# Two-operand products and comparisons of VectorE become three-operand ones, and an activation of layer 3 stays in PSUM, in a four-layer graph network

**Trace summary.** The page is one execution under the profiler, slowest core; times in us unless marked ns, Lnnn a source line. Parts: engine busy times, 40 slices in busy tenths (PEclk is TensorE's granted clock), DMA queues, the critical chain, the costliest instruction groups (busy, mean ns, idle before and its releaser), DMA issues. The chain is left out here.

```text
span 5067.3 us, 79635 instructions
## 1 busy us (share of the span) xinstructions
PE 3191.9 (63%) x16421; PEld 2473.3 (49%) x16421; DVE 3213.3 (63%) x8034; ACT 1625.9 (32%) x4109; POOL 3586.0 (71%) x3443
## 2 busy tenths in 40 slices
PE   3355555555355555557588888888846666666666
PEld 2255555455233333334478787878734333333333
DVE  8666666666355555558455555555556777777775
ACT  7311111111244444444122222222223343344432
POOL 6677777777677777765677777777543777777773
PEclk9999999999855555555677777777755888888985
DMA  2133333333476766651566666666532555555552
GB/s 54 46 76 76 76 76 74 75 76 76 133 211 207 210 208 209 206 182 38 204 235 231 230 231 235 227 235 226 182 72 65 167 173 170 166 179 173 175 169 74
DMA packets 666451, 775.94 MB, mean 153 GB/s; under 512 B 259392, under 2 KB 529587, under 8 KB 666388
## 3 DMA queue, kind: packets, MB, share of 16 engines
q1 hardware_dynamic: 404340, 454.83, 29.2%
q0 software_dynamic: 111360, 133.32, 11.0%
q10 hardware_dynamic: 150688, 187.09, 10.2%
HBM read 428.34 MB, written 346.54 MB: 153 GB/s over the span
## 5 line engine op out<-in xcount | busy, mean ns | idle before, releaser
L1839 POOL DMA_INDIRECT e_feats<-n_tab,e_idx x808 | 879.9, 1089 | 315.0 <-issue 239.9
L2051 POOL DMA_INDIRECT e_bg<-b_tab,e_idx x808 | 832.9, 1031 | 257.8 <-issue 228.9
L652 POOL DMA_INDIRECT rec_s<-r_rec,r_place_i x808 | 821.7, 1017 | 247.7 <-issue 223.6
L1583 POOL DMA_INDIRECT e_x<-in_x,e_idx x707 | 728.4, 1030 | 237.6 <-issue 213.0
L614 PE MATMUL r_got<-r_seen,r_hot_t 128*128 128x25 f32 x1616 | 379.7, 388 | 448.7 <-issue 308.3
L614 PEld LDWEIGHTS r_got<-r_seen,r_hot_t 128*128 128x128 f32 x1616 | 359.9, 328 | 464.9 <-issue 309.6
L1903 PE MATMUL e_qp<-e_qg,e_same 128*128 128x194 f32 x1616 | 500.5, 496 | 41.5 <-DVE e_same L1970 41.0
L1903 PEld LDWEIGHTS e_qp<-e_qg,e_same 128*128 128x128 f32 x1616 | 469.6, 311 | 42.2 <-issue 42.2
L556 DVE SCALAR_TENSOR_TENSOR r_junk<-r_row,key,consts 128x128 bf16<-128x128 int32 x808 | 238.4, 351 | 341.0 <-DMA r_row<-in_src_flat 341.0
L2134 DVE SCALAR_TENSOR_TENSOR e_bg<-e_wd,weight_s,e_bg 128x128 f32<-128x128 f32 x808 | 230.7, 347 | 262.6 <-DMA e_bg<-b_tab,e_idx 262.5
L2091 PE MATMUL e_z<-e_h,e_w 128*128 128x512 f32 x404 | 282.2, 787 | 167.8 <-ACT e_h L2111 167.8
(11 more groups left out here) (370 smaller groups left out, 7195.5 us busy)
## 6 DMA issues: line engine op xcount, KB each, us to landing
run<-e_rows ACTq DMA_DIRECT2D x404, 256.0 KB
run<-e_rows ACTq DMA_DIRECT2D x101, 784.0 KB
q_rows<-e_zero SPq DMA_DIRECT2D x101, 776.0 KB
e_qg<-q_rows SPq DMA_DIRECT2D x101, 776.0 KB, 4.4
r_row<-in_src_flat SPq DMA_DIRECT2D x202, 256.0 KB
a_rows<-e_zero SPq DMA_DIRECT2D x101, 512.0 KB
e_ag<-a_rows SPq DMA_DIRECT2D x202, 256.0 KB, 3.8
e_dst<-dst_keys SPq DMA_DIRECT2D x101, 256.0 KB
```

The costliest lines, as they stand in the source:

```text
L652: pool.indirect_dma_start(rec_s, bass.IndirectOffsetOnAxis(place_i[:, ch.s, t:t + 1], 0), rec[:, ch.s, t, :], None).then_inc(sent[ch.s], 16)
L1583: pool.indirect_dma_start(sent_x[:, un.s, q, h, :], None, a["x"], bass.IndirectOffsetOnAxis(idx[:, un.s, h, q:q + 1], 0)).then_inc(got[un. ...
L1839: pool.indirect_dma_start(feats[:, un.s, t, 0:D], None, n_tab, bass.IndirectOffsetOnAxis(idx[:, un.at(four), t:t + 1], 0)).then_inc(got[un ...
L2051: pool.indirect_dma_start(b_g[:, ch.s, t, :], None, b_tab, bass.IndirectOffsetOnAxis(idx[:, ch.s, t:t + 1], 0)).then_inc(got[ch.s], 16)
```

**Old kernel.**

| what | value |
|---|---|
| median time of 3 runs | 5067.63 us (5051.32 to 5072.19) |
| the profiled execution's own time | 5069.14 us |
| its span in the trace | 5067.3 us |
| busy: GpSimd, VectorE, TensorE, ScalarE | 3586.0, 3213.3, 3191.9, 1625.9 us |
| sort: 808 scatters (L652), mean of one | 1017 ns |
| layers 0 and 1: 707 gathers (L1583), mean of one | 1030 ns |
| layer 2: 808 gathers (L1839), mean, shortest, median, longest | 1089, 938, 944, 2338 ns |
| layer 3: 808 gathers (L2051), mean of one | 1031 ns |
| TENSOR_TENSOR 128x512 f32 (L1743), mean | 683 ns |
| SCALAR_TENSOR_TENSOR 128x512 f32 with a constant (L1732), mean | 667 ns |
| VectorE idle before L2134, for layer 3's gathered rows | 262.5 us |
| TensorE idle before L1637, for layer 0's gathered rows | 176.2 us |
| VectorE idle before L1979 (layer 2, reads gathered rows) | 0.0 us |
| VectorE idle before L556 in the sort, for the DMA of `row` | 341.0 us |

**Computes.**

```python
# layer 0: messages to dst
edge_feat = mish(nodes[senders] + edges @ We + be)      # mish(x) = x * tanh(softplus(x))
aggr = segment_sum(edge_feat, receivers)
# layer 1: sum, max and mean of 32 edge attributes by src
seg_sum, seg_max = segment_sum(edge_attr, row), segment_max(edge_attr, row)
# layer 2: attention over dst, 2 heads of 64
alpha = sum(q[tgt] * (k[src] + e), -1) / 8
ex = exp(alpha - segment_max(alpha, tgt)[tgt])
agg = segment_sum(ex / den[tgt] * (v[src] + e), tgt)
# layer 3: messages by row (= src)
e = silu(concat([h[row], h[col], dist]) @ eW1 + eb1)
e = silu(e @ eW2 + eb2)
agg = segment_sum(e, row)
```

**Change tried.** Ten VectorE instructions whose two tensor operands both lie in SBUF change from `tensor_tensor` to `scalar_tensor_tensor` with a neutral constant (add 0 or multiply by 1). The product of layer 2 becomes two instructions, one for each head. In layer 3 the second Silu writes back into its own PSUM bank, the scan reads it from there, and the matmul that writes this bank next waits for the scan. Scans are otherwise left as they are, that of layer 0 included.

```diff
 # histogram and sort (the same for hot_lane, hot_blk, dlane, dblk)
-dve.tensor_tensor(hot_lane[:, ch.s], bcast_mid(iota_b[:, :], TPC),
-                  bcast_last(lane[0][:, cols], P), ALU.is_equal).then_inc(hot_made, 1)
+dve.scalar_tensor_tensor(hot_lane[:, ch.s], bcast_mid(iota_b[:, :], TPC), 0.0,
+                         bcast_last(lane[0][:, cols], P), ALU.add, ALU.is_equal).then_inc(hot_made, 1)
...
 # layer 0, mish
-dve.tensor_tensor(t[:, un.p], w[:, un.p], r[:, un.p], ALU.mult).then_inc(t_made, 1)
+dve.scalar_tensor_tensor(t[:, un.p], w[:, un.p], 1.0, r[:, un.p], ALU.mult, ALU.mult).then_inc(t_made, 1)
...
-dve.tensor_tensor(m[:, un.p], t[:, un.p], y[:, un.s], ALU.mult).then_inc(m_made, 1)
+dve.scalar_tensor_tensor(m[:, un.p], t[:, un.p], 1.0, y[:, un.s], ALU.mult, ALU.mult).then_inc(m_made, 1)
...
 # layer 2, compare and multiply
-dve.tensor_tensor(same[:, s], dst_row[:, s], bcast_last(dst_col[:, bass.ds(un.n * PER, PER)], P),
-                  ALU.is_equal).then_inc(same_made, 1)
+dve.scalar_tensor_tensor(same[:, s], dst_row[:, s], 0.0, bcast_last(dst_col[:, bass.ds(un.n * PER, PER)], P),
+                         ALU.add, ALU.is_equal).then_inc(same_made, 1)
...
-dve.tensor_tensor(weighted[:, un.p].rearrange("p t (h f) -> p t h f", h=2),
-                  pr[:, un.p].rearrange("p (t h) -> p t h", h=2).unsqueeze(3).to_broadcast([P, PER, 2, GW]),
-                  feats[:, un.s].unsqueeze(2).to_broadcast([P, PER, 2, GW]),
-                  ALU.mult).then_inc(weighed, 1)
+for h in range(2):
+    mm = dve.scalar_tensor_tensor(weighted[:, un.p, :, h * GW:(h + 1) * GW],
+                                  bcast_last(pr[:, un.p].rearrange("p (t h) -> p h t", h=2)[:, h], GW),
+                                  1.0, feats[:, un.s], ALU.mult, ALU.mult)
+mm.then_inc(weighed, 1)
...
 # layer 3: TensorE, ScalarE, VectorE
-wait(pe, h2_made, ch.n - 1)
+wait(pe, scanned, ch.n - 1)
 hold(pe)
 pe.matmul(z2[ch.p], w2[:, :], h1[:, ch.p], start=True, stop=True).then_inc(z2_made, 1)
...
-wait(act, scanned, ch.n - 1)
-act.activation(h2[:, ch.p], z2[ch.p], ACT.Silu, bias=b2[:, :]).then_inc(h2_made, 1)
+act.activation(z2[ch.p], z2[ch.p], ACT.Silu, bias=b2[:, :]).then_inc(h2_made, 1)
...
-dve.tensor_tensor_scan(scan[:, ch.p], keep3[:, ch.s], h2[:, ch.p],
+dve.tensor_tensor_scan(scan[:, ch.p], keep3[:, ch.s], z2[ch.p],
                        0.0 if ch.first else scan[:, 1 - ch.p, CH - 1:CH],
                        ALU.mult, ALU.add).then_inc(scanned, 1)
```

More of the change, by code:

```diff
@@ L364, in hots @@
                                 at = (un.n * 2 + j) * TPC
-                                dve.tensor_tensor(hot_lane[:, un.s * 2 + j, 0:TPC - 1], bcast_mid(iota_b[:, :], TPC - 1),
+                                dve.scalar_tensor_tensor(hot_lane[:, un.s * 2 + j, 0:TPC - 1], bcast_mid(iota_b[:, :], TPC - 1), 0.0,
                                                   bcast_last(lane[0][:, bass.ds(at, TPC - 1)], P),
-                                                  ALU.is_equal).then_inc(lanes, 1)
-                                dve.tensor_tensor(hot_blk[:, un.s * 2 + j], bcast_mid(iota_b[:, 0:BLOCKS], TPC),
+                                                  ALU.add, ALU.is_equal).then_inc(lanes, 1)
+                                dve.scalar_tensor_tensor(hot_blk[:, un.s * 2 + j], bcast_mid(iota_b[:, 0:BLOCKS], TPC), 0.0,
                                                   bcast_last(blk[0][:, bass.ds(at, TPC)], BLOCKS),
-                                                  ALU.is_equal).then_inc(blks, 1)
+                                                  ALU.add, ALU.is_equal).then_inc(blks, 1)
                         pipeline(dve, [(index, 0), (hots, 1)], UNITS, RING)
@@ L549, in hots @@
                             wait(dve, place_cast, ch.n + 1 - RING)
-                            dve.tensor_tensor(hot_lane[:, ch.s], bcast_mid(iota_b[:, :], TPC),
-                                              bcast_last(lane[0][:, cols], P), ALU.is_equal).then_inc(hot_made, 1)
-                            dve.tensor_tensor(hot_blk[:, ch.s], bcast_mid(iota_b[:, 0:BLOCKS], TPC),
-                                              bcast_last(blk[0][:, cols], BLOCKS), ALU.is_equal).then_inc(hot_made, 1)
+                            dve.scalar_tensor_tensor(hot_lane[:, ch.s], bcast_mid(iota_b[:, :], TPC), 0.0,
+                                              bcast_last(lane[0][:, cols], P), ALU.add, ALU.is_equal).then_inc(hot_made, 1)
+                            dve.scalar_tensor_tensor(hot_blk[:, ch.s], bcast_mid(iota_b[:, 0:BLOCKS], TPC), 0.0,
+                                              bcast_last(blk[0][:, cols], BLOCKS), ALU.add, ALU.is_equal).then_inc(hot_made, 1)
                             wait(dve, row_in[ch.s], ch.landed(1))
@@ L563, in dst_hots @@
                             wait(dve, dadded, ch.n + 1 - RING)
[L564 to L567, removed]
+                            dve.scalar_tensor_tensor(dlane[:, ch.s], bcast_mid(iota_b[:, :], TPC), 0.0,
+                                              bcast_last(lane[1][:, cols], P), ALU.add, ALU.is_equal).then_inc(dhot_made, 1)
+                            dve.scalar_tensor_tensor(dblk[:, ch.s], bcast_mid(iota_b[:, 0:BLOCKS], TPC), 0.0,
+                                              bcast_last(blk[1][:, cols], BLOCKS), ALU.add, ALU.is_equal).then_inc(dhot_made, 1)
                         def follow(ch):
@@ L2027, in edges3 @@
                 keep3 = sb("e3_keep", [P, RING, CH], BF16, ctx)
-                af, zs, h1, h2, scan = (sb("e3_" + n, [P, 2, CH], F32, ctx) for n in ("af", "zs", "h1", "h2", "scan"))
+                af, zs, h1, scan = (sb("e3_" + n, [P, 2, CH], F32, ctx) for n in ("af", "zs", "h1", "scan"))
                 rows = sb("e3_rows", [P, 2, TPC, P], F32, ctx)
```

**Predicted.** The prediction took GpSimd to set the pace in the sort, layers 0 and 1 and layer 3, and TensorE's loop in layer 2. It summed 65 + 25 + 30 + 5 = 125 us, so 4942 us, range 4890 to 5005 us.

**Effect.** Run time went down by 1.0%.

The changed kernel took 5011.8 us in the median of 4 runs (5009.14 to 5016.45), the kernel before 5063.65 us in 4 runs (5051.32 to 5072.19): a ratio of 0.9895 with a 95% interval of 0.9878 to 0.9911. It is faster by about 1%, less than half of the 125 us that were forecast, and 7 us above the top of the forecast range. The profiled execution has a span of 5014.7 us, against 5067.3 us before.

A forecast was written before the change was run, and what follows sets the result against it.

The forecast's parts named there:

- layer 3's share: Layer 3: gathers fall from 1031 to 944 ns, 70 us over 808 of them, of which 65 us were counted.
- and the new forms not to: All changed stages: two-operand VectorE work on SBUF holds back GpSimd's issue, three-operand instructions do not; a gather beside one took 0.94 us.
- the 25 us for layers 0 and 1: Layers 0 and 1: 61 us were lost to holds; 25 us come back, as the scan keeps both operands in SBUF.
- the 30 us for the sort: Sort: freed scatters are worth about 48 us, of which 30 us were counted because another loop looks almost as long.
- 65 + 5 = 70 us: The terms for layer 3 (65 us) and layer 2 (5 us at most).
- The row of the kernel before that was taken as proof: Timeline row: a gather beside a SCALAR_TENSOR_TENSOR of two SBUF operands took 0.94 us, against 1.23 us beside a scan.
- expected almost nothing from freeing them: Layer 2: TensorE's loop sets the pace, so the freed 117 us of gathers bring about 5 us at most.
- the sort's second limit: Sort: a loop through landed scatters, the records' and `row`'s loads and VectorE, almost as long as GpSimd's own work.
- the rival at 5100 us: Layer 3's matmul wait and layer 2's split add 0.1 to 0.2 us a step, new forms still hold GpSimd; over 0.5% slower: 0.02.

**Why the prediction was wrong.**

**The main cause of the measured outcome.** The kernel became 1% faster (5063.65 to 5011.8 us) because one operand of layer 3's second scan moved from SBUF to PSUM. While that scan read both operands from SBUF, an indirect DMA of GpSimd that began during it was held until it ended; GpSimd's gathers set the pace of that loop; their mean fell from 1031 to 953 ns, and the loop from 1077.9 to 1015.2 us. Layer 3's part of the change alone (the operand and its waits) took 5010.97 us (ratio 0.988). The rest of the change alone, the ten instructions that changed form with layer 2's product split, took 5060.9 us (ratio 0.9994). With the moved waits kept and the operand alone put back, the kernel took 5064.37 us.

**Right: a hold of VectorE on GpSimd, and layer 3's share.** The prediction read off the timeline that a gather which begins under a scan of two SBUF operands ends 0.75 us after it, and counted 65 us for layer 3. It gave 62.7 us. The size is near partly by luck: the forecast took every gather to become free (944 ns), which is 70 us, and took 5 us off without a row for them. The mean stopped at 953 ns, as layer 3's own three-operand instructions went on holding gathers. The forecast also said that VectorE's own times would stay, and they did: 683 to 685 ns for layer 0's first product, 695 and 695 ns for the sort's larger comparison.

**Wrong: the step "and the new forms not to".** The prediction took the three-operand form to leave GpSimd free. It does not. In the changed kernel a gather beside layer 0's three-operand product took 1.36 us, the sort's scatters stayed at 1024 ns (1017 before) and layer 0's gathers at 1035 ns (1030 before). So the 25 us for layers 0 and 1 and the 30 us for the sort never came; their gather and scatter spans grew by 4.1 and 4.9 us instead. The sort's spans are 1071.4 to 1073.1 us in the three kernels with the new comparisons and 1068.2 to 1069.2 us in the three with the old ones, so the new form may even cost some 3 us there. Layer 0's growth does not go with the form: 946.0 and 946.6 us in the two kernels whose layer 3 scan reads PSUM, 941.9 to 943.1 us in the four others; its cause is open. Without the two terms the sum is 65 + 5 = 70 us, 4998 us.

**How the row misled.** The row of the kernel before that was taken as proof had a three-operand instruction starting at 4503.80 us and a gather at 4503.82 us with the plain 0.94 us. Two things hid the hold. Those instructions are short, 347 ns each, so the most that they can add is small: in the changed kernel, where nothing else in that loop has two SBUF operands, a gather in the middle of them took 1.06 us, and the longest of 808 took 1110 ns. And the gather began only 0.02 us after the first of them, and so may have come first. A scan of 1.26 us was compared with an instruction of about a quarter of its length, at one point of its course. The trace of the kernel before already held the answer, further on in the same loop:

```profile
4146.08 1.14 DVE L2134 SCALAR_TENSOR_TENSOR e_bg<-e_wd,weight_s,e_bg 128x128 f32<-128x128 f32 x4 [0.69 <-DMA e_bg<-b_tab,e_idx]
4146.45 1.06 POOL L2051 DMA_INDIRECT e_bg<-b_tab,e_idx  x1 [0.31 <-issue]
```

Of the 54 gathers there that began 0.1 to 0.2 us into one of these three-operand instructions, 53 took over 0.96 us. The hold by the new form could be read before any run.

**Right: layer 2.** Its gathers were the most held, and the prediction expected almost nothing from freeing them, since VectorE waits there for TensorE and never for gathered rows. The mean fell from 1089 to 1010 ns, and the loop's 1193.1 us became 1192.3 us; the time that gathers no longer took came back as idle time before them for their index tile, `e_idx` (75.1 to 147.4 us). But what shortened them was not the form: the product split in two in the old form, alone, gave the same 1011 ns.

**Open: the sort's second limit.** The prediction gave the sort only 30 of 48 us because of a loop through landed scatters and loads. No run shortened the scatters, so nothing here shows whether that loop would have taken over. The range's low end of 4890 us allowed for both stages giving all; its high end of 5005 us left only 7 us above the 4998 us that the same sum gives if the form does nothing. That case was named only in the rival at 5100 us, together with losses that did not occur. The measured 5011.8 us lie another 7 us higher: layer 3 gave 62.7 us and layer 2 only 0.8 us, and the other stages took some of that back.

**What to carry to other kernels.**

Where indirect DMAs of GpSimd set the pace, count the long VectorE instructions with two SBUF operands that run beside them, scans above all, and put one operand of each into PSUM: a few lines gave 1% here. Changing the operation with the same operands gave nothing. Splitting an instruction shortened the hold in layer 2 and brought no time, as that loop does not wait for its gathers; no run splits one where GpSimd sets the pace. Before two cases are called different from a timeline, compare instructions of like length with the other engine starting well inside both, and look at many such pairs and not at one.

**What the runs showed of the hardware.**

The hold is decided near the start of the indirect DMA: held ones end 0.75 to 0.82 us after VectorE's instruction, against 0.94 us for a free one, so only about the first 0.12 to 0.19 us of a gather seem to need what VectorE holds (an estimate from these three numbers). Who comes first matters. In layer 0 of the changed kernel a gather that began 0.08 us after a scan was not held, and nor were the 11 others that began in the scan's first 0.11 us; all 67 that began later, with more than 0.3 us of the scan left, were:

```profile
1930.46 1.33 DVE L1752 TENSOR_TENSOR_SCAN e_scan<-e_keep,e_scan,e_m 128x512 f32<-128x512 bf16 x1 [0.23 <-DVE e_m L1747]
1930.54 0.94 POOL L1583 DMA_INDIRECT e_x<-in_x,e_idx  x1 [0.30 <-issue]
```

Here the scan took 1.33 instead of 1.28 us, as if VectorE had waited about 0.05 us for GpSimd; in the sort a comparison took 0.75 instead of 0.69 us beside a scatter that began 0.03 us after it. The page "SBUF — State Buffer" of the Trainium skill, section "Who interferes with whom", says that issue order decides who blocks. By the recorded starts the traces agree except in the first 0.1 us, where the scan's start comes first and the gather still isn't held. The same page of the Trainium skill, section "Summary: rules for kernel authors", has the second one to issue fully block until the first finishes. This holds here for VectorE's side (the gather waits for all that is left of a 1.28 us scan) but not for GpSimd's (a gather of 0.94 us cost the scan 0.05 us).

Two SBUF operands are not the only way to hold a gather. Layer 0 has a TENSOR_SCALAR with one tensor operand, in SBUF, and in the kernel before a gather that began 0.11 us into it took 1.14 us and ended 0.82 us after it (1510.53 + 1.14 - 1510.85):

```profile
1510.42 0.43 DVE L1738 TENSOR_SCALAR e_cap<-e_y 128x512 f32<-128x512 f32 x1 [5.18 <-ACT e_y L1706]
1510.53 1.14 POOL L1583 DMA_INDIRECT e_x<-in_x,e_idx  x1 [0.30 <-issue]
```

No run changed this instruction, so what it costs is open. Layer 3's gathers averaged 1017 to 1031 ns in the four traces in which both operands of its scan lay in SBUF; why they differ is open too.
